# Layer 2's attention as one pipeline, layer 3's products placed in norm and softmax gaps, and a folded second feed-forward

### What is the reference?

```python
def _L1_ffn_ref(x, W, bias, A, Bf, coeffs, scales):
    out = jnp.einsum('bsd,od->bso', x, W) + bias
    xa = jnp.einsum('bsd,erd->ebsr', x, A)                 # 16 experts of rank 16
    w = coeffs * scales
    upd = jnp.einsum('ebsr,eor,e->bso', xa, Bf, w)
    return out + upd
def _L2_xattn_ref(...):                                    # 32 heads of 128, 8 key heads
    q = rmsnorm((hidden_states @ q_proj_w.T).reshape(...).transpose(0, 2, 1, 3), q_norm_w)
    k = rmsnorm(jnp.repeat(k, 4, axis=1), k_norm_w); v = jnp.repeat(v, 4, axis=1)
    scores = jnp.einsum('bhqd,bhkd->bhqk', q, k) * scale + attention_mask
    attn = jax.nn.softmax(scores.astype(jnp.float32), axis=-1).astype(q.dtype)
    return jnp.einsum('bhqk,bhkd->bhqd', attn, v).transpose(0, 2, 1, 3).reshape(B, Q, 4096) @ o_proj_w.T
def _L3_xattn_ref(...):                                    # 16 heads of 96, 4 key heads
    hidden = jnp.concatenate([context, latents], axis=1)   # keys and values: context and x
    ...
x = x + jnp.tanh(g_xattn[1]) * _L1_xattn_ref(_layernorm(x), ctx, ...)
x = x + jnp.tanh(g_ffn[1]) * _L1_ffn_ref(_layernorm(x), ...)
x = x + jnp.tanh(g_xattn[2]) * _L2_xattn_ref(_layernorm(x), ctx, mask, ...)
x = x + jnp.tanh(g_ffn[2]) * _L2_ffn_ref(_layernorm(x), ...)     # weights rounded to three values
x = x + jnp.tanh(g_xattn[3]) * _L3_xattn_ref(_layernorm(x), ctx, ...)
```

### Which lines change?

1. Layer 1's feed-forward: W' = W + A (coeffs scales) Bf is computed on TensorE (A transposed, then three products for each of four blocks of 128 rows) during layer 1's attention and in the norm behind it. The feed-forward is then one product of four terms. The bias, times its gate, is added to x beforehand.
2. Layer 1's softmax: for three of four groups the last multiplication moves from VectorE to GpSimd.
3. Layer 2: the second half of its values is computed in the norm before layer 2, and their two swapped copies come by DMA from SBUF to SBUF instead of two products and two copies. Step i of the attention does queries i, outputs i-8, values i-7, scores i-5 and the transposed weights i-6.
4. Layer 3: the context's keys are computed in the norm before the feed-forward of layer 2, its values in the norm behind it, the rest interleaved by hand.
5. keep_warm is called for the last norm alone. The weight stream is reordered.

```diff
--- before.py
+++ after.py
...
-LN_WARM = {1: 0, 2: 0, 3: 5, 4: 4, 5: 4, 6: 3, 7: 4}
-SOFTMAX_WARM = {2: (5, 1), 3: (2, 1)}
+LN_WARM = {1: 0, 2: 0, 3: 0, 4: 0, 5: 0, 6: 0, 7: 4}
+L2_LAG = 5
...
-    queue += pieces("l2v0", "l2v1") + f2("u2", "d2") + pieces("l1o", "f1ab", "f1w")
+    queue += pieces("l2v0", "f1ab") + f2("u2", "d2") + pieces("f1w", "l1o", "l2v1")
...
+    at = queue.index(("ring", "l2q6"))
+    queue[at:at] = [("swap", 0), ("swap", 1)]
...
-            def l2_swap(half):
-                dst = gemm.fill(pe, ("l2vs", half))
-                l2_v_ring(half).copied(pe, ("l2v", half))
-                nc.tensor.matmul(dst, swap, l2_v[:, 4 * half:4 * half + 4, :].rearrange("p j d -> p (j d)"), start=True, stop=True).then_inc(gemm.ready, 1)
...
+            def f1_turn(c):
+                w = weights("f1ab")
+                dst = gemm.fill(pe, ("f1at", c))
+                for kc in range(KC):
+                    mm = nc.tensor.transpose(dst[:, kc * P:(kc + 1) * P], w[:, kc * F1_ER + c * P:kc * F1_ER + (c + 1) * P], ident)
+                mm.then_inc(gemm.ready, 1)
+            def f1_merge(kc, parts=range(3)):
+                ab, w = weights("f1ab"), weights("f1w")
+                for c in range(2):
+                    gemm.copied(pe, ("f1at", c))
+                key = ("f1w", kc)
+                dst = quad.fill(pe, key) if parts[0] == 0 else quad.bank(key)
+                terms = [(f1["at"][:, c, kc * P:(kc + 1) * P], ab[:, KC * F1_ER + c * D:KC * F1_ER + (c + 1) * D]) for c in range(2)]
+                terms.append((ident, w[:, kc * D:(kc + 1) * D]))
+                mm = product(dst, [terms[i] for i in parts], parts[0] == 0, parts[-1] == 2)
+                if parts[-1] == 2:
+                    mm.then_inc(quad.ready, 1)
+            f1_turn(0)
...
-            l2_rows(gemm, "v", 1)
-            l2_swap(0)
-            l2_swap(1)
-            l2_turn_keys(0)
-            l2_turn_keys(1)
-            for g in range(4):
+            f1_turn(1)
+            def l1_turn(g):
...
+            f1_merge(0)
+            l1_turn(0)
+            f1_merge(1)
+            l1_turn(1)
+            f1_merge(2, range(0, 1))
+            l1_turn(2)
+            l1_turn(3)
+            f1_merge(2, range(1, 2))
...
+            f1_merge(2, range(2, 3))
...
+            f1_merge(3)
+            read_by("f1ab", quad)
+            read_by("f1w", quad)
             turn_x(3)
-            w = weights("f1ab")
-            dst = gemm.fill(pe, "f1a")
+            dst = gemm.fill(pe, "f1y")
             turned(3)
-            for c in range(2):
-                mm = product(dst[:, c * P:(c + 1) * P], [(w[:, kc * F1_ER + c * P:kc * F1_ER + (c + 1) * P], xT[:, kc, :]) for kc in range(KC)])
-            mm.then_inc(gemm.ready, 1)
-            ww = weights("f1w")
-            dst = gemm.fill(pe, "f1y")
-            product(dst, [(xT[:, kc, :], ww[:, kc * D:(kc + 1) * D]) for kc in range(KC)], last=False)
-            gemm.copied(pe, "f1a")
-            product(dst, [(l1["xa"][:, c, :], w[:, KC * F1_ER + c * D:KC * F1_ER + (c + 1) * D]) for c in range(2)], first=False).then_inc(gemm.ready, 1)
-            read_by("f1ab", gemm)
-            read_by("f1w", gemm)
-            def outputs(layer, a, j, hd, groups, o_read):
+            for kc in range(KC):
+                quad.copied(pe, ("f1w", kc))
+            product(dst, [(xT[:, kc, :], f1["w"][:, kc, :]) for kc in range(KC)]).then_inc(gemm.ready, 1)
+            l2_rows(gemm, "v", 1)
...
+            def l2_attention():
+                for i in range(L2_KV + L2_LAG + 1):
+                    if i < L2_KV:
+                        group_queries(2, i, REP * L2_HD)
+                    if i == 0:
                         dst = turn.fill(pe, "abs")
                         pe.wait_ge(abs_row_ready, 1)
                         nc.tensor.matmul(dst[:, 0:3], ones, abs_row[:, :], start=True, stop=True).then_inc(turn.ready, 1)
-                    if j >= 1:
-                        turn_queries(j - 1)
-                scores(1)
-                for j in range(1, groups + 2):
-                    if 1 <= j <= groups:
-                        dst = turn.fill(pe, ("pt", layer, j - 1))
-                        if j <= 2:
-                            keep_warm(dst, SOFTMAX_WARM[layer][j - 1])
-                        pe.wait_ge(p_ready, j)
-                        d = a["d"][:, (j - 1) % 2, :, :].rearrange("p h k -> p (h k)")
-                        for i in range(d.shape[-1] // P):
-                            mm = nc.tensor.transpose(dst[:, i * P:(i + 1) * P], d[:, i * P:(i + 1) * P], ident)
-                        mm.then_inc(turn.ready, 1)
-                    if j == 1:
-                        turn_queries(groups - 1)
-                    if j + 1 < groups:
-                        scores(j + 1)
-                    if j >= 2:
-                        outputs(layer, a, j - 2, hd, groups, o_read)
-                    if 1 <= j <= groups:
-                        dst = [quad.fill(pe, ("o", layer, j - 1, half)).rearrange("p (h n) -> p h n", h=REP) for half in range(halves(layer))]
-                        turn.copied(pe, ("pt", layer, j - 1))
-                        for half in range(halves(layer)):
-                            for b in range(OWN_B):
-                                tok = slice(b * S, (b + 1) * S)
-                                if layer == 2:
-                                    v = (l2_v if half == b else l2_vs)[half * S:(half + 1) * S, j - 1, :]
-                                    mm = nc.tensor.matmul(dst[half][0:hd, 0:REP // 2, tok], v, a["pt"][half * S:(half + 1) * S, (j - 1) % 2, :, tok], start=True, stop=True)
-                                else:
-                                    v = a["v"][:, b, (j - 1) * hd:j * hd]
-                                    mm = nc.tensor.matmul(dst[half][0:hd, :, tok], v, a["pt"][:, (j - 1) % 2, :, tok], start=True, stop=True)
-                            mm.then_inc(quad.ready, 1)
+                    if i >= L2_LAG + 3:
+                        outputs(2, l2, i - L2_LAG - 3, L2_HD, L2_KV, l2_o_read)
+                    if i >= L2_LAG + 2:
+                        l2_values(i - L2_LAG - 2)
+                    if 1 <= i <= L2_KV:
+                        turn_queries(2, l2, i - 1, L2_HD)
+                    if L2_LAG <= i < L2_KV + L2_LAG:
+                        l2_scores(i - L2_LAG)
+                    if i >= L2_LAG + 1:
+                        turn_weights(2, l2, i - L2_LAG - 1, l2_p_ready)
+                outputs(2, l2, L2_KV - 2, L2_HD, L2_KV, l2_o_read, range(0, 2))
+                l2_values(L2_KV - 1)
+                outputs(2, l2, L2_KV - 2, L2_HD, L2_KV, l2_o_read, range(2, REP))
+                outputs(2, l2, L2_KV - 1, L2_HD, L2_KV, l2_o_read)
             turn_x(4)
+            l2_turn_keys(0)
+            l2_turn_keys(1)
             turned(4)
-            for half in range(2):
-                turn.copied(pe, ("l2kt", half))
-                gemm.copied(pe, ("l2vs", half))
-            attention(2, l2, L2_HD, L2_KV, l2_p_ready, l2_o_read)
+            l2_attention()
...
-            l3_kv(0, (ctx_own, ctx_own))
...
+            l3_product("k", 0, ctx_own)
+            turn_x(5)
+            turned(5)
+            feed_forward(2)
+            l3_product("v", 0, ctx_own)
+            turn_x(6)
             l3_turn_keys(0)
-            turn_x(6)
             turned(6)
-            l3_kv(1, (xT, l3["xs"]))
+            l3_product("k", 1, xT)
+            group_queries(3, 0, REP * L3_HD)
+            l3_turn_keys(1)
+            group_queries(3, 1, REP * L3_HD)
+            turn_queries(3, l3, 0, L3_HD)
+            group_queries(3, 2, REP * L3_HD)
+            pe.wait_ge(l3_xs_ready, 2)
+            l3_product("v", 1, l3["xs"])
             for i in range(2):
                 read_by(f"l3kv{i}", quad)
-            l3_turn_keys(1)
-            for s in range(2):
-                quad.copied(pe, ("l3v", s))
-                turn.copied(pe, ("l3kt", s))
-            attention(3, l3, L3_HD, L3_KV, l3_p_ready, l3_o_read)
+            turn_queries(3, l3, 1, L3_HD)
+            l3_scores(0)
+            group_queries(3, 3, REP * L3_HD)
+            turn_queries(3, l3, 2, L3_HD)
+            l3_scores(1)
+            turn_weights(3, l3, 0, l3_p_ready)
+            turn_queries(3, l3, 3, L3_HD)
+            l3_values(0)
+            l3_scores(2)
+            l3_outputs(0)
+            turn_weights(3, l3, 1, l3_p_ready)
+            l3_scores(3)
+            l3_values(1)
+            turn_weights(3, l3, 2, l3_p_ready)
+            l3_outputs(1)
+            l3_values(2)
+            turn_weights(3, l3, 3, l3_p_ready)
+            l3_outputs(2, range(0, 2))
+            l3_values(3)
+            l3_outputs(2, range(2, REP))
+            l3_outputs(3)
...
+                elif kind == "swap":
+                    l2_v_ring(name).copied(sp, ("l2v", name))
+                    js = slice(4 * name, 4 * name + 4)
```

(178 more changed lines are left out.)

258 lines of the change are left out of this document (105 added, 153 removed).

### What does the profiler show before the change?

How to read it: one execution, slowest core, us unless ns; L and a number is a source line. 1 busy time by engine, 2 the same in 40 slices (tenths; PEclk the granted TensorE clock), 3 DMA queues, 4 the chain that set the end, 5 groups by cost and what they waited for, 6 DMA issues and landing times.

```text
span 360.3 us, 4854 instructions; the slowest of 8 cores (355.1 to 360.3 us)
## 1 busy us (share of the span) xinstructions
PE 322.3 (89%) x1905; PEld 186.5 (52%) x1905; DVE 150.8 (42%) x297; ACT 132.8 (37%) x296; POOL 55.4 (15%) x65
## 2 busy tenths in 40 slices
PE   6699998759987869998999999898999898999996
PEld 2588876434545434533444545445864565444452
DVE  0657736574641922126767765102330147111100
ACT  2616447643346553125875314301213113221110
POOL 1716005632040000004541000000000000000000
PEclk9899999976999958999999999999999999999999
DMA  6999960029996802058666065552000891552800
GB/s 175 322 328 282 345 213 2 3 59 329 340 328 239 336 1 116 11 224 265 208 229 233 5 227 146 131 163 87 0 3 1 277 351 72 160 160 93 301 0 30
DMA packets 11703, 61.23 MB, mean 170 GB/s; under 512 B 1312, under 2 KB 2080, under 8 KB 6432
## 3 DMA queue, kind: packets, MB, share of 16 engines
q1 hardware_dynamic: 11680, 60.92, 51.4%
HBM read 60.65 MB, written 0.26 MB: 169 GB/s over the span
## 4 chain that ended last, share of the span: by engine, by line
PE 70%; DVE 13%; ACT 8%; issue 5%; DMA 2%; POOL 2%; SPq 0%; DVEq 0%; ACTq 0%
PE psum L331 47%; ACT area_a L944 6%; PE psum L413 5%; PE psum L352 4%; PE psum L668 2%; DMA area_b<-ctx_dram 2%; PE psum L429 2%; PE psum L711 1%; DVE area_a L1450 1%; DVE area_a L1368 1%; POOL area_a L934 1%; PE psum L491 1%; DVE area_a L1448 1%; PE psum L402 1%; PE psum L694 1%
## 5 line engine op out<-in xcount | busy, mean ns | idle before, releaser
L944 ACT ACTIVATE area_a<-psum 128x128 f32<-128x128 f32 (+8 forms) x127 | 50.7, 423 | 135.5 <-PE psum L331 54.4
L331 PE MATMUL psum<-ring,area_a 128*128 128x512 f32 (+2 forms) x102 | 48.6, 621 | 3.3 <-ACT area_a L944 3.3
L331 PE MATMUL psum<-ring,xT 128*128 128x512 f32 (+2 forms) x100 | 41.1, 556 | 1.1 <-ACT xT L944 1.1
L876 POOL TENSOR_TENSOR ln_rstd<-ln_ve,minus_half 128x1 f32<-128x1 f32 (+1 forms) x11 | 6.9, 631 | 199.4 <-DVE ln_ve L1276 199.4
L331 PEld LDWEIGHTS psum<-ring,area_a 128*128 128x128 f32 (+1 forms) x102 | 19.4, 199 | 25.6 <-issue 24.9
L331 PE MATMUL psum<-area_ar 128*128 128x512 f32 x96 | 24.5, 414 | 4.8 <-DVE area_ar L1300 4.8
L331 PE MATMUL psum<-area_a,xT 128*128 128x512 f32 (+3 forms) x68 | 26.0, 524 | 2.8 <-ACT area_a L944 1.6
L331 PEld LDWEIGHTS psum<-ring,xT 128*128 128x128 f32 x100 | 18.3, 190 | 18.0 <-issue 12.6
L352 PE MATMUL psum<-consts 128*128 128x512 f32 x58 | 26.7, 598 | 0.0
L331 PE MATMUL psum<-ring,ctx_own 128*128 128x512 f32 (+2 forms) x56 | 25.7, 594 | 0.0
L413 PE MATMUL psum<-area_ar 128*128 128x512 f32 x96 | 24.3, 400 | 0.3 <-issue 0.3
(11 more groups left out here) (162 smaller groups left out, 435.0 us busy)
## 6 DMA issues: line engine op xcount, KB each, us to landing
ring<-stream_dram SPq DMA_DIRECT2D x25, 1024.0 KB, 6.1
area_a<-stream_dram SPq DMA_DIRECT2D x10, 1024.0 KB, 6.5
area_b<-f_dram SPq DMA_DIRECT2D x6, 1024.0 KB, 15.7
ring<-stream_dram SPq DMA_DIRECT2D x5, 768.0 KB, 5.1
area_b<-ctx_dram SPq DMA_DIRECT2D x4, 512.0 KB, 8.7
area_a<-stream_dram SPq DMA_DIRECT2D x2, 768.0 KB, 5.1
area_b<-f_dram SPq DMA_DIRECT2D x2, 704.0 KB, 10.9
area_b<-l0w_dram SPq DMA_DIRECT2D x4, 256.0 KB, 8.3
```

The source lines that it names most:

```text
L331: mm = nc.tensor.matmul(dst, lhs, rhs, start=first and n == 0, stop=last and n == len(terms) - 1)
L876: nc.gpsimd.tensor_tensor(ln_rstd[:, at:at + n], ln_ve[:, at:at + n], minus_half[:, 0:n], ALU.pow).then_inc(rstd_ready, 1)
L944: return nc.scalar.activation(dst, src, function, **kw)
```

### What were the times without the change?

| what | value |
|---|---|
| time, median of 3 | 361.98 us (361.79 to 362.07) |
| the profiled execution | 362.14 us; span of the slowest core (core 0) 360.3 us |
| spans of the 8 cores | 355.1 to 360.3 us |
| granted TensorE clock, mean | 0.960 to 0.975 |
| busy share, core 0 | TensorE 89%, weight loads 52%, VectorE 42%, ScalarE 37%, GpSimd 15% |
| keep_warm multiplications (L352) | 58 records, 26.7 us busy |
| HBM read | 60.65 MB, 169 GB/s over the span |

### Faster or slower?

Run time went down by 7.6%.

The kernel takes 333.99 us (333.03 to 335.17, 4 runs) against 362.02 us before; the ratio is 0.9238, with a 95% interval of 0.9216 to 0.9261. That is 28.0 us less. It is faster, as forecast, but by more than the range (336.5 to 347 us) allowed.

A forecast was written before the change was run, and what follows sets the result against it. The prediction took TensorE to bound the kernel from 104 us on, with gaps at norms and softmaxes. Gains of 7.4, 6.8, 4 and 4.5 us, totalling 22.7, less 2 us for waits, gave 341.3 us, range 336.5 to 347.

The forecast's parts named there:

- The product behind norm 3: Layer 1's feed-forward product behind the norm: falls from 7.19 us to four terms, 3.67 us, a gain of 3.5 us.
- one operation less for the bias and the key transposes added: Between layers 1 and 2: one VectorE operation less gains 0.7 us; two key transposes back at layer 2's start cost 1.2 us.
- The gap behind layer 2's feed-forward: Norm behind layer 2's feed-forward: the norm itself needs about 4 us of the 9.4, so 4 us are gained.
- The softmax chain's 2 us: Layer 1's softmax: VectorE loses three multiplications of 0.69 us, a gain of 2 us.
- Layer 3's attention: Layer 3: 3.0 us of warm-up, the wait of 1.61 us and smaller ones go, a gain of 4.5 us.
- smaller ones: Layer 3: further short waits said to go, given no size of their own within the 4.5 us.
- Layer 2's stage: Layer 2: the pipeline removes warm-ups of 4.56 and 1.1 us, 0.7 us softmax wait, about 1.7 us tail waits; gain 6.8 us.
- new waits on ScalarE: Layer 2: the pipeline may leave a wait or two on ScalarE, allowed for in the 6.8 us.
- Layer 1 up to layer 2's first product: Layer 1, with fold, softmax, output product, bias and layer 2's returning key transposes: a gain of 7.4 us in sum.
- The 2.4 us of the clock: Layer 1's output product: back from half clock, 6.05 us to 3.67, as TensorE is fuller before it; gain 2.4 us.
- The 2 us taken off: Whole kernel: 2 us subtracted from the 22.7 us gain for waits that the tighter order makes.
- The weights came in time: Weight transfers: should arrive in time, as the DMA engines are only half used there; no size given.

### Why the change gained more than predicted

**The main cause.** TensorE bounds this kernel from 104 us on (before, it is busy for 233 of the 256 us from there on), and the change removes time in which it stood or multiplied for nobody, by putting products there that don't need the new x. Three parts were undone alone in the kernel after (times on the scale of 361.98 us for the kernel before, 334.4 us for the one after). With layer 2's attention back in its old order the kernel took 340.5 us, 6.1 us more, and the stage 85.1 us against 76.8. With all of layer 3's products back in their old order it took 343.7 us, 9.3 us more, and its two stretches 11.3 us more. With layer 1's feed-forward not folded it took 339.9 us, 5.5 us more, of which 3.5 us lie in the stretch that the fold shortens. These are 20.9 of the 27.6 us (0.0762 of 361.98). The rest wasn't undone alone by time. With layer 1's three softmax multiplications back on VectorE its stage grew by 2.1 us, but the whole kernel took the same time (334.6 us), as a feed-forward further on ran faster. The values, swaps and discarded multiplications taken out of layer 1's attention and norm are argued from the rows to make up what is left.

**It wasn't the removal of the discarded multiplications, nor the clock.** With 25 of them dropped from the kernel before and nothing in their place it took 371.7 us, 9.7 us more: the mean granted clock of its cores was 0.906 to 0.919, where the kernel before had 0.934 to 0.974 on the same chip. Real products in the gaps hold the clock as well: 0.969 after on the slowest core, for 0.966 before, with none of these left. The clock itself gave little. Before, layer 1 lost about 4.4 us to it on core 0 (the output product 6.05 us for 3.67, the weighted values 2.67 for 1.09, four transposes 1.09 for 0.63), and the kernel after loses 1.5 us in layer 2's feed-forward: about 3 of the 28.0 us, an estimate from these rows.

**Where the forecast was right.** It said that TensorE bounds, that gaps are what counts, and that the kernel would be faster. The product behind norm 3 fell from 7.19 to 3.67 us, as forecast; with one operation less for the bias and the key transposes added, the stretch from norm 3 to layer 2 shrank by 3.4 us (13.5 to 10.1), for which 3.0 were forecast. The gap behind layer 2's feed-forward shrank from 9.35 to 4.70 us, 4.65 us for 4.0. The softmax chain's 2 us for three multiplications less on VectorE came as 2.1.

**Where it failed: three terms of the sum, all too small, and an allowance that wasn't due.** On core 0 the four stages gave 10.0, 8.5, 4.65 and 6.6 us, 29.8 together, where 7.4, 6.8, 4 and 4.5 were forecast, 22.7 together.

- Layer 3's attention was put at 4.5 us and gave 6.6 (from the key product of x to norm 7, 53.2 to 46.5 us). The forecast named 3.0 us of discarded multiplications, the wait of 1.61 us "and smaller ones"; the first two are 4.6 us already, so the smaller ones stood in the sum at nothing. Its own trace has them, before, core 0:

```profile
294.65 1.98 PE L352 MATMUL psum<-consts 128*128 128x512 f32 x4
...
299.63 1.02 PE L352 MATMUL psum<-consts 128*128 128x512 f32 x2
301.81 0.66 PE L694 MATMUL psum<-consts,area_a 128*128 128x128 f32 x4 [1.16 <-DVE area_a L1450]
...
308.76 3.67 PE L331 MATMUL psum<-area_a 96*128 96x512 f32 x8 [0.34 <-ACT area_a L944]
...
314.07 3.67 PE L331 MATMUL psum<-area_a 96*128 96x512 f32 x8 [0.34 <-ACT area_a L944]
...
319.38 3.67 PE L331 MATMUL psum<-ring,area_a 96*128 96x512 f32 x8 [0.78 <-ACT area_a L944]
```

  With the 1.61 us these are 7.2 us. About 1.0 us is left after:

```profile
271.85 1.07 PE L850 MATMUL psum<-area_a 128*96 128x256 f32 x4 [0.30 <-issue]
...
280.85 3.67 PE L340 MATMUL psum<-area_a 96*128 96x512 f32 x8 [0.34 <-ACT area_a L1033]
...
286.16 1.95 PE L340 MATMUL psum<-area_a 96*128 96x512 f32 x4 [0.34 <-ACT area_a L1033]
```

- Layer 2's stage was put at 6.8 us and gave 8.5 (85.3 to 76.8 us). The forecast listed 8.1 us of discarded multiplications and waits and then took 1.3 us off for new waits on ScalarE. After, one such wait of 0.46 us is left in the loop's tail, where before there were two of 0.46 and one of 0.82:

```profile
215.26 1.96 PE L340 MATMUL psum<-ring,area_a 128*128 128x512 f32 x4 [0.46 <-ACT area_a L1033]
```

- Layer 1 up to layer 2's first product was put at 7.4 us and gave 10.0. Of the 2.6 us that were missed, 1.2 lie before the output product (18.8 us from the query product on, for 22.0): the forecast priced the softmax there, but not the weighted values, which had run at the lower clock as well (2.67 us, and 1.09 after) and by these rows account for it. 1.0 lies in the norm: its ten discarded records took 4.45 us, but the chain of add, statistics, root and scaling needs only 3.1 us (133.24 to 136.36 after), so the surplus had been on the path. Both rows, before, core 0:

```profile
129.89 2.67 PE L606 MATMUL psum<-area_a 128*32 128x256 f32 x16
...
139.23 4.45 PE L352 MATMUL psum<-consts 128*128 128x512 f32 x10
```

  The 2.4 us of the clock came as forecast (6.05 us to the pace of 3.6). Its reason, that TensorE is fuller before the output product, fits the kernel after, whose clock is full there. It isn't needed for the term, though: with the fold undone and the gap left empty the same product also took 3.67 us, since the clock fell earlier and was back in time. So this term was in part luck.
- The 2 us taken off "for waits that the tighter order makes" weren't due: no stage grew by new waits. What came instead is a clock that falls at the start of layer 2's feed-forward, 9.26 to 9.28 us for 7.72 on seven of eight cores, 1.5 us. Why it falls there stays open. With layer 2 or layer 3 in its old order, or the softmax on VectorE, these records took 7.7 us on all cores, but those kernels ran later and the kernel after wasn't traced beside them, so order and chip can't be told apart.

The weights came in time, as forecast: no product of the kernel after from layer 1's attention to layer 3 waits for a transfer in the rows, although the mean rate of HBM reads rose from 169 to 184 GB/s.

### What carries over to other kernels?

When TensorE bounds and stands in gaps that a norm or softmax imposes, move products there that need no new data; that can gain up to the gap's length and here it also held the clock, so the discarded multiplications could go. Dropped alone, they left the clock to fall. Price such a change by adding every wait and every surplus row of discarded multiplications in the stage, small ones too, and don't discount the sum for waits that no row shows. When parts are undone one at a time, check the distant stretches on all cores as well: a fall of the clock can stand in one run and not in the other and hide 1 to 2 us. Trace the kernel that they are compared with on the same chip.

### What did the runs show of the hardware?

- The clock of TensorE fell in or behind a thin stretch, and whatever ran then paid. Behind a wait of 4.76 us transposes of 0.63 us took 1.09 us, and the product 9 us after that wait ran at full pace; before, with the thin stretch 6 us later, that product took up to 6.05 us instead of 3.67.
- The same instructions with the same neighbours can meet either clock: the first 32 records of layer 2's feed-forward took 9.26 to 9.28 us on seven cores and 7.73 us on the eighth of one execution.
- The granted clock wasn't always at full or half. In dense work it stood at 0.81 for up to about 15 us at a time, and products of 3.60 us took 4.3 to 4.5 us: in the last feed-forward of all six experiments, on both chips, and in layer 2's loop with the fold undone.
- GpSimd multiplied 128x512 float32 by a broadcast operand (eight columns, each over 64 elements) in 1.04 us, VectorE in 0.69 us. The Trainium skill (Trainium Architecture — The Big Picture, The five engines, in one table) puts GpSimd at twice VectorE's time for streaming elementwise work; here it was 1.5 times, and worth it, since GpSimd had little else to do there.
